# An edge-max chain on VectorE split into two interleaved half chains per partition

**Profiler page.** The page is one execution under the profiler, slowest core; times in us unless marked ns, Lnnn a source line. Parts: engine busy times, 40 slices in busy tenths (PEclk is TensorE's granted clock), DMA queues, the critical chain, the costliest instruction groups (busy, mean ns, idle before and its releaser), DMA issues. The chain is left out here.

```text
span 3223.6 us, 22682 instructions
## 1 busy us (share of the span) xinstructions
PE 1461.4 (45%) x7414; PEld 1195.0 (37%) x7414; DVE 1711.3 (53%) x3295; ACT 701.7 (22%) x817; POOL 1623.3 (50%) x1657
## 2 busy tenths in 40 slices
PE   6311322212222111111111110048899999999998
PEld 6300111101111000000000000037699999999998
DVE  6545545445554444554444554358755555555644
ACT  6200000000000000000000000013555565656554
POOL 1577777777777777777777777762100000000000
PEclk9655666556566555555555555569899999999999
DMA  7666666666666666566656566640324243343231
GB/s 229 201 222 214 225 233 218 230 219 220 228 218 227 207 203 208 199 207 203 208 200 206 200 206 212 199 138 26 117 80 134 104 145 121 111 132 110 99 110 70
DMA packets 166265, 567.07 MB, mean 176 GB/s; under 512 B 32742, under 2 KB 69798, under 8 KB 158980
## 3 DMA queue, kind: packets, MB, share of 16 engines
q1 hardware_dynamic: 82740, 346.77, 29.0%
q0 software_dynamic: 83408, 218.87, 23.2%
HBM read 328.58 MB, written 236.93 MB: 175 GB/s over the span
## 5 line engine op out<-in xcount | busy, mean ns | idle before, releaser
L613 POOL DMA_INDIRECT ring<-runs,src_i x1564 | 1537.9, 983 | 555.0 <-issue 404.1
L694 DVE SCALAR_TENSOR_TENSOR ring<-ring,pen 128x256 f32<-128x256 f32 x1564 | 763.6, 488 | 1002.3 <-DMA ring<-runs,src_i 953.3
L813 PE MATMUL ps<-tab,sel 128*128 128x392 f32 x392 | 249.4, 812 | 1507.7 <-DVE sel L701 1507.7
L813 PEld LDWEIGHTS ps<-tab,sel 128*128 128x128 f32 x392 | 119.0, 319 | 1635.5 <-DVE sel L701 1545.8
L1341 ACT ACTIVATE av<-ps,vecs 128x896 f32<-128x896 f32 x224 | 246.3, 1099 | 330.3 <-PE ps L185 330.3
L943 ACT ACTIVATE wbh<-wbr 128x1024 fp32r<-128x1024 f32 x1 | 1.1, 1056 | 1087.9 <-DMA wbr<-in_wgT 1087.9
L1489 DVE TENSOR_TENSOR h2l<-av,h2h 128x896 fp32r<-128x896 f32 x112 | 122.3, 1093 | 203.6 <-ACT h2h L1343 203.6
L1496 DVE SCALAR_TENSOR_TENSOR y<-ps,wv,y 128x256 f32<-128x256 f32 x392 | 168.7, 478 | 109.7 <-PE ps L1689 109.0
L1687 PE MATMUL ps<-fw,h2h 128*128 128x256 f32 x784 | 224.4, 286 | 3.3 <-DVE h2l L1489 3.3
L1688 PE MATMUL ps<-fw,h2l 128*128 128x256 f32 x784 | 221.8, 283 | 0.0
L1689 PE MATMUL ps<-fw,h2h 128*128 128x256 f32 x784 | 221.5, 283 | 0.0
(11 more groups left out here) (256 smaller groups left out, 2666.6 us busy)
## 6 DMA issues: line engine op xcount, KB each, us to landing
runs<-ring SPq DMA_DIRECT2D x136, 896.0 KB, 4.1
fw<-wsp SPq DMA_DIRECT2D x56, 1536.0 KB, 6.4
runs<-ring SPq DMA_DIRECT2D x102, 768.0 KB, 3.9
ring<-runs,src_i POOLq DMA_INDIRECT x1564, 3.0
res_d<-x_all SPq DMA_DIRECT2D x7, 896.0 KB
y<-res_d SPq DMA_DIRECT2D x7, 896.0 KB, 6.6
part<-in_Wx SPq DMA_DIRECT2D x16, 384.0 KB, 5.1
wsp<-part_hi SPq DMA_DIRECT2D x16, 384.0 KB, 4.5
```

The lines of the kernel that those rows point to most:

```text
L613: pool.indirect_dma_start(ring[:, k, :], None, runs[0:N, :], bass.IndirectOffsetOnAxis(ap=src_i[:, STEPS * i + k:STEPS * i + k + 1], axis= ...
L694: dve.scalar_tensor_tensor(out=ring[:, k, :], in0=ring[:, before, :], scalar=pen[:, STEPS * i + k:STEPS * i + k + 1], in1=ring[:, k, :], o ...
L813: r = pe.matmul(ps[:, b, 0:Q + 1], sel[:], tab[:, b, :], start=True, stop=True)
```

**Starting point.**

| | before |
| --- | --- |
| time, median of 3 runs | 3226.62 us (3224.58 to 3228.97) |
| the profiled execution: its time, its span | 3225.42 us, 3223.6 us |
| VectorE busy | 1711.3 us (53%) |
| GpSimd busy | 1623.3 us (50%) |
| TensorE busy (matmul) | 1461.4 us (45%) |
| ScalarE busy | 701.7 us (22%) |
| first and last gather into the ring start at | 100.1 and 2113.4 us |

**Computes.**

```python
h = batch_norm(x @ w1.T + b1, g1, bt1)
diff = h[src] - h[dst]
m = jax.ops.segment_max(diff, dst, num_segments=N)
m = jnp.where(jnp.isfinite(m), m, 0.0)
hg = jnp.concatenate([h, m], axis=-1)
hg = jax.nn.gelu(batch_norm(hg @ wg.T + bg, gg, btg))
out = batch_norm(hg @ w2.T + b2, g2, bt2) + res
...
y = jnp.einsum('bfeh,ehd->bfed', h, Wo) + bo        # experts
return jnp.einsum('bfed,fe->bfd', y, w)
```

**Patch.** A partition's window of 1564 edges is treated as two halves of 782 edges, each with a running maximum of its own. Even steps serve the first half, odd steps the second, and a step depends on the step two before it. The ring, the gathers' indices and the stores (two pieces for each partition) follow this order. A round has six groups, of 8 and 6 steps, where it had seven. The two compares that make the selection matrix, and the two counts, are spread over chain steps and are ordered by semaphores where a drain stood between them. The boundary repair joins 256 half windows where it joined 128 windows, with two gathers and two scatters. The head sets a penalty at the start of the second half and counts the first run of each half.

```diff
-NG = 7
-GS = (7, 7, 7, 7, 6, 6, 6)
+NG = 6
+GS = (8, 8, 8, 8, 8, 6)
 GO = tuple(sum(GS[:g]) for g in range(NG + 1))
 STEPS = GO[NG]
...
+HALF = WIN // 2
+HSTEPS = STEPS // 2
+W2 = 2 * P
...
-                    dve.tensor_copy(dst0, dst_i[:, 0:1])
+                    dve.tensor_copy(dst0[:, 0:1], dst_i[:, 0:1])
+                    dve.tensor_copy(dst0[:, 1:2], dst_i[:, HALF:HALF + 1])
+                    dve.drain()
+                    dve.memset(pen[:, HALF:HALF + 1], 1.0)
                     dve.drain()
                     dve.tensor_scalar(pen[:], pen[:], NEG, None, ALU.mult)
...
-                    dve.tensor_scalar(junk[:], tab[:, :, 0:Q], dst0, None, ALU.is_equal, ALU.add, accum_out=first_len)
+                    for h in range(2):
+                        dve.tensor_scalar(junk[h][:, 0:2, :], tab[:, 2 * h:2 * h + 2, 0:Q], dst0[:, h:h + 1], None,
+                                          ALU.is_equal, ALU.add, accum_out=first_len[:, h:h + 1])
...
-            return runs[N:, :].rearrange("(p w) n -> p (w n)", w=WIN)[:, bass.ds(step * C, n * C)]
+            return runs[N:, :].rearrange("(p h s) n -> p h (s n)", h=2, s=HALF)[:, :, step * C:(step + n) * C]
+
+        def ring_rows(a, n):
+
+            return ring[:].rearrange("p (h a) n -> p h (a n)", h=2)[:, :, a * C:(a + n) * C]
+
+        def edge(i, k):
+
+            return (k % 2) * HALF + HSTEPS * i + k // 2
+
+        def row_of(k):
+
+            return (k % 2) * HSTEPS + k // 2
...
-                            pool.indirect_dma_start(ring[:, k, :], None, runs[0:N, :],
-                                                    bass.IndirectOffsetOnAxis(ap=src_i[:, STEPS * i + k:STEPS * i + k + 1], axis=0)
+                            e = edge(i, k)
+                            pool.indirect_dma_start(ring[:, row_of(k), :], None, runs[0:N, :],
+                                                    bass.IndirectOffsetOnAxis(ap=src_i[:, e:e + 1], axis=0)
...
-                    sp.dma_start(run_rows(STEPS * i + GO[g], GS[g]),
-                                 ring[:, GO[g]:GO[g + 1], :].rearrange("p s n -> p (s n)")).then_inc(s_st[g], 16)
+                    sp.dma_start(run_rows(HSTEPS * i + GO[g] // 2, GS[g] // 2), ring_rows(GO[g] // 2, GS[g] // 2)).then_inc(s_st[g], 16)
...
                 def chain(i, k):
+
+                    n, e, at = STEPS * i + k, edge(i, k), row_of(k)
                     if k in GO:
                         dve.wait_ge(s_g[GO.index(k)], gathered(i, GO.index(k)))
-                    if STEPS * i + k:
-                        dve.wait_ge(s_ch, STEPS * i + k)
-                    before = k - 1 if k else (0 if i == 0 else STEPS - 1)
-                    dve.scalar_tensor_tensor(out=ring[:, k, :], in0=ring[:, before, :],
-                                             scalar=pen[:, STEPS * i + k:STEPS * i + k + 1], in1=ring[:, k, :],
+                    if n >= 2:
+                        dve.wait_ge(s_ch, n - 1)
+                    before = at - 1 if k >= 2 else (at if i == 0 else at + HSTEPS - 1)
+                    dve.scalar_tensor_tensor(out=ring[:, at, :], in0=ring[:, before, :], scalar=pen[:, e:e + 1], in1=ring[:, at, :],
                                              op0=ALU.add, op1=ALU.max).then_inc(s_ch, 1)
 
-                def choose(t):
-                    dve.tensor_scalar(sel[:], iof[:], w_from[:, t:t + 1], None, ALU.is_ge)
-                    dve.drain()
+                def choose_from(t):
+                    if t:
+                        dve.wait_ge(s_count, t)
+                    dve.tensor_scalar(sel[:], iof[:], w_from[:, t:t + 1], None, ALU.is_ge).then_inc(s_from, 1)
+
+                def choose_upto(t):
+                    dve.wait_ge(s_from, t + 1)
                     dve.scalar_tensor_tensor(out=sel[:], in0=iof[:], scalar=w_upto[:, t:t + 1], in1=sel[:],
                                              op0=ALU.is_lt, op1=ALU.mult).then_inc(s_sel, 1)
 
-                def count(t):
+                def count_below(t):
                     dve.wait_ge(s_win, t + 1)
-                    dve.tensor_scalar(junk[:], ps[:, 0:4, 0:Q], nodef[:, t:t + 1], None, ALU.is_le, ALU.add, accum_out=cnt[:, 0, t:t + 1])
-                    dve.drain()
-                    dve.tensor_scalar(junk[:], ps[:, 0:4, 0:Q], nodef[:, t:t + 1], None, ALU.is_equal, ALU.add, accum_out=cnt[:, 1, t:t + 1])
-                    dve.tensor_copy(cnt[:, 2, t:t + 1], ps[:, 3, Q:Q + 1])
+                    dve.tensor_scalar(junk[0][:], ps[:, 0:4, 0:Q], nodef[:, t:t + 1], None, ALU.is_le, ALU.add, accum_out=cnt[:, 0, t:t + 1])
+
+                def count_equal(t):
+                    dve.tensor_scalar(junk[1][:], ps[:, 0:4, 0:Q], nodef[:, t:t + 1], None, ALU.is_equal, ALU.add, accum_out=cnt[:, 1, t:t + 1])
+                    dve.tensor_copy(cnt[:, 2, t:t + 1], ps[:, 3, Q:Q + 1]).then_inc(s_count, 1)
...
-                            if at == 0 and 0 <= j <= NT:
-                                if j:
-                                    count(j - 1)
-                                if j < NT:
-                                    choose(j)
+                            if 0 <= j < NT:
+                                if at == 0:
+                                    choose_from(j)
+                                if at == 2:
+                                    choose_upto(j)
+                                if at == 18:
+                                    count_below(j)
+                                if at == 22:
+                                    count_equal(j)
...
-                dve.tensor_scalar(has[:, 0:1], node[:, 0:1], float(WIN), float(N - 1), ALU.mult, ALU.add)
-                dve.drain()
-                dve.tensor_tensor(has[:, 0:1], has[:, 0:1], first_len, ALU.add)
-                dve.drain()
-                dve.tensor_copy(fixi[:], has[:, 0:1])
+                dve.tensor_copy(rowf[0:1, 0:W2 - 1], rowi[0:1, 0:W2 - 1])
+                dve.tensor_copy(rowf[0:1, W2:2 * W2 - 1], rowi[0:1, W2:2 * W2 - 1])
+                dve.memset(rowf[0:1, W2 - 1:W2], 0.0)
+                dve.memset(rowf[0:1, 2 * W2 - 1:2 * W2], 0.0)
+                for h in range(2):
+                    dve.tensor_scalar(has[:, h:h + 1], node[:, 0:1], float(WIN), float(N - 1 + h * HALF), ALU.mult, ALU.add)
+                dve.drain()
+                dve.tensor_tensor(has[:, 0:2], has[:, 0:2], first_len, ALU.add)
+                dve.drain()
+                dve.tensor_copy(fixi[:], has[:, 0:2])
...
-                lastd, firstd = ps[:, 0, 256:256 + P], ps[:, 0, 256 + P:256 + 2 * P]
+                lastd, firstd = ps[:, 0, 0:W2], ps[:, 0, W2:2 * W2]
...
-                    dve.tensor_tensor_scan(scan[:, k, 0:P], start_pen, ps[:, 4, k * P:(k + 1) * P], NEG, ALU.add, ALU.max)
+                    dve.tensor_tensor_scan(scan[:, k, :], start_pen, ps[:, 4, k * W2:(k + 1) * W2], NEG, ALU.add, ALU.max)
                 dve.drain()
                 for k in range(KC):
-                    r = dve.tensor_tensor(tailT[:, k, 1:P], scan[:, k, 0:P - 1], take_pen[:, 0:P - 1], ALU.add)
+                    r = dve.tensor_tensor(tailT[:, k, 1:W2], scan[:, k, 0:W2 - 1], take_pen[:, 0:W2 - 1], ALU.add)
...
-                    r = pe.transpose(ps[:, 4, k * P:(k + 1) * P], ring[:, STEPS - 1, k * P:(k + 1) * P], ident[:])
+                    for h in range(2):
+                        r = pe.transpose(ps[:, 4, k * W2 + h:(k + 1) * W2:2], ring[:, (h + 1) * HSTEPS - 1, k * P:(k + 1) * P], ident[:])
                 r.then_inc(s_c5, 1)
                 pe.wait_ge(s_c6, 1)
                 for k in range(KC):
-                    r = pe.transpose(ps[:, 5, k * P:(k + 1) * P], tailT[:, k, :], ident[:])
+                    for h in range(2):
+                        r = pe.transpose(ps[:, 5, h * C + k * P:h * C + (k + 1) * P], tailT[:, k, h::2], ident[:])
...
-                pool.indirect_dma_start(fix[:], None, runs, bass.IndirectOffsetOnAxis(ap=fixi[:], axis=0)).then_inc(s_fg, 16)
+                for h in range(2):
+                    pool.indirect_dma_start(fix[:, h, :], None, runs, bass.IndirectOffsetOnAxis(ap=fixi[:, h:h + 1], axis=0)).then_inc(s_fg, 16)
                 pool.wait_ge(s_p2d, 1)
-                pool.indirect_dma_start(runs, bass.IndirectOffsetOnAxis(ap=fixi[:], axis=0), fix[:], None).then_inc(s_fx, 16)
-                pool.wait_ge(s_fx, 16)
+                for h in range(2):
+                    pool.indirect_dma_start(runs, bass.IndirectOffsetOnAxis(ap=fixi[:, h:h + 1], axis=0), fix[:, h, :], None).then_inc(s_fx, 16)
+                pool.wait_ge(s_fx, 32)
```

More of the change, by code:

```diff
@@ L66 @@
 STEPN = NE * (NT // TPC)
-assert NCH * TPC == NT and WIN * P >= E and (P - 1) * WIN < E and 4 * Q == WIN and SLOT0 + SLOTW * NT < STEPS * PG
+assert NCH * TPC == NT and WIN * P >= E and (P - 1) * WIN < E and 4 * Q == WIN and SLOT0 + SLOTW * NT - 4 < STEPS * PG and 2 * HALF == WIN and all(n % 2 == 0 for n in GS)
 class Plan:
@@ L254, in build @@
```

(48 more changed lines are left out.)

**Forecast.** GpSimd's gathers were taken to set the pace. Fewer bursts (-7 us), the chain's end (-1), the repair (+3) and the head (+0.3) summed to about -5 us: 3222 us, range 3209 to 3236.

**Outcome.** The edit cost 0.6% of the run time.

The changed kernel takes 3245.31 us (median of 8 runs, 3241.30 to 3250.06) and the kernel before 3225.97 us (8 runs, 3224.41 to 3228.98). The ratio is 1.006, with a 95% interval of 1.0049 to 1.0071: slower by 19 us. The profiled execution of the changed kernel took 3255.71 us (span 3253.9), some 10 us over its own median, so a difference of spans comes out larger than the 19 us.

The account below looks back on a forecast made before the run.

Parts of the forecast that it names:

- fewer bursts of chain steps: Gather stage: six groups a round make 204 bursts instead of 238, so less stretch of GpSimd's gathers, about -7 us.
- the chain's end: Behind the last gather: the chain's six steps, 3.1 us before, may end 1 us sooner.
- the repair: Boundary repair: second gather and scatter at 1.26 us each, scans twice as long, with transposes +3 us in all.
- the head: Start of the kernel: a drain and a split compare are added, taken as +0.3 us.
- steps that follow one another closer: Chain steps closer than 0.52 us may shorten bursts or hit GpSimd more often; left at zero.
- the chain is not what the stage waits for: Gather stage: VectorE idles 953.3 us until gathers land, so little of a shorter chain can reach the end.
- GpSimd's pace: Gather stage: gathers average 983 ns against at least 949, so some 53 us over the 1564 are stretch.
- 0.22 us of stretch for each: Gather stage: long gathers lie at a burst's start and end; stretch shared over 238 bursts gives 0.22 us each.
- The three gathers that the forecast read: Gathers around one burst in the timeline before: long ones of 1.19 and 1.06 us beside one of 0.96.
- strongest way to end slower: Gather stage: tightly packed steps stretch each gather 10 ns more, 16 us; about 3245 us with repair; any slower outcome 0.13.

**Why the prediction was wrong.**

The forecast was 3222 us: -7 us for fewer bursts of chain steps, -1 for the chain's end, +3 for the repair, +0.3 for the head, nothing for steps that follow one another closer. Measured were 3245.3 us.

The main cause of the measured outcome: the alternating half chains let VectorE's steps follow one another without a gap, every 0.396 us instead of about 0.52, and a gather that begins under them loses 0.123 us in the mean instead of 0.065. GpSimd, which gathers without a stop from 100 to 2137 us and sets the pace of the stage, loses 55.1 us to this instead of 40.4, with gathers of 1.3 us and over left aside. With only the wait on the step just before put back into the changed kernel, the time fell from 3245.3 to 3233.7 us, and the gathers' mean from 998 to 983 ns, that of the kernel before.

- That the chain is not what the stage waits for, so that shortening it gains hardly anything at the end: right. Chain busy time fell by 112 us, to 651.6, and VectorE's idle time before the chain rose by 162.
- That the change acts in this stage through GpSimd's pace, and that long gathers lie on chain steps: right. With each step cut to one of 256 channels, the gathers' mean fell to 956 ns and the time to 3187.8 us, with the stores unchanged.
- "0.22 us of stretch for each" burst, hence -7 us for 34 bursts fewer: wrong. The long gathers were read as the first and last of a burst, and the stretch was put down to the burst; it belongs to every gather that begins while a step runs, by where in that step it begins. The three gathers that the forecast read began 0.12, 0.055 and 0.25 us after the start of a step and lost 0.24, 0.00 and 0.11 us. With only the seven groups of a round made six in the kernel before, the time was 3225.3 us beside 3227.2, a ratio of 0.9992 (0.9983 to 1.0002), and the stretch 39.3 us beside 40.4.
- The effect of closer steps, "I leave that at zero": this is the step that failed. It is +14.7 us of stretch in the profiled executions and 12 to 13 us in the time. The bursts did get shorter, 441 gathers under a step instead of 615, but those lost 0.123 us each instead of 0.065: 441 x 0.123 = 54, 615 x 0.065 = 40. In the traces the loss falls by 1 us for each us that a gather begins later in a step, down to nothing, and steps that follow at 0.396 us leave less room in which a gather loses nothing: 31% of the gathers inside a burst instead of 48%. The forecast had this as its strongest way to end slower, 10 ns more on each gather and 3245 us; the measured time is 3245.3. That it fits to 0.3 us is partly luck: it spoke of more gathers stretched, and fewer were, each by more; its 10 ns were a guess, where the mean gather took 15 ns more. It was priced and then given a chance of 0.13 for any slower outcome: the rows showed the interference, and a change that packs the interfering engine's work closer had no claim to zero.
- The larger repair, +3 us, and the chain's last six steps, -1 us: together +3.8 us from the last gather to the next stage, where the sum had +2. The six steps do end sooner (2.46 us instead of 3.09), so the repair was put too low, by one execution of each kernel. The head, +0.3 us, is not shown: the first gather starts 0.5 us later in the profile after, but over six profiled executions it starts at 100.1 and 102.2 us with the head of before, and at 100.5, 102.0, 100.5 and 101.9 us with the new one.

Beside the 19.3 us between the medians, stretch and repair give 14.7 + 3.8 = 18.5 us. It is an account from one execution of each kernel, not a proof of each term. The changed kernel with that one wait put back still takes 6.5 us more than before (interval 4.5 to 11), where the repair gives 3.8 (5.8 in that kernel's own profiled execution); what is left, up to 3 us, stays open. With the compares and counts put back together, once in 29 steps, and the rest of the change kept, the time was 3253.5 us, 7 to 8 us slower still. So the parts of the change pull apart: without the spreading the change costs 26 to 28 us, and the spreading gives 7 to 8 back, which the forecast had as worth nothing.

Of the page "SBUF — State Buffer" in the Trainium skill, section "Who interferes with whom": it says that a VectorE instruction with two inputs in SBUF contends with a GpSimd instruction that reads SBUF, and one with at most one SBUF input and outside the two-port modes does not. The traces agree as far as they go: the chain step (two ring rows from SBUF) goes with a mean stretch of 0.07 to 0.14 us on the gathers that begin under it, which read their row numbers from SBUF, and gathers under a count from PSUM take 0.95 us. The page also infers that descriptor generation, which needs the write interface, is not stalled by `tensor_tensor`, which takes only the shared read interface. In its summary the page says that the second of the two to issue blocks fully until the first finishes. That fits: what a gather loses falls by 1 us for each us that it begins later in a step, and in unbroken bursts of 3.25 us it is at most 0.33 us, less than one step of 0.478 us, 1.3 us and over left aside. The inference does not carry over to indirect gathers: here gathers are stretched under a step that reads two inputs from SBUF. Which access of the gather is held up, no run here shows.

**What to carry to other kernels.**

When GpSimd issues gathers back to back and sets the pace, VectorE's instructions are not free even if VectorE idles half the time: find which of them stretch the gathers that begin under them, and price the change in stretch, not in VectorE's busy time. Removing bubbles between dependent VectorE steps can cost more on the other engine than it gives, because the bubbles were where the gathers got in. In this case steps of one channel took nearly all the stretch away (a gather took 956 ns in the mean instead of 998), and counts that read PSUM, spread between the steps, came with 7 to 8 us less; widths between 1 and 256 channels were not tried.

**What the runs showed of the hardware that was not expected.**

- A gather loses 0.065 us in the mean under steps 0.52 us apart and 0.123 us under steps 0.396 us apart; one that begins under no step loses nothing (0.001 us).
- A gather that begins 0.10 to 0.34 us after a step's start loses the time that is left until about 0.36 us after it (0.24 us at 0.12, 0.11 us at 0.25). So a long or a short gather in a timeline tells where in a step it began, not at which end of a burst.
- The chain's whole cost to GpSimd is larger than the change's: with steps of one channel the gather stage lasts 1970.2 us, 43 less than the 2013.3 of before.
- Independent steps of 128x256 f32 start 0.396 us apart though each lasts 0.478, where dependent ones, each waiting on the step just before it, start about 0.52 apart.
- A few gathers take 1.3 to 2.6 us (5 to 17 in a profiled execution), also with steps of one channel; their cause stays open.
